# Message-passing network: node blocks of 128, and late projections copied straight into the SBUF node table

### Which function is being tuned?

```python
for l in range(6):
    W = ssp(edge_attr @ mlp_w1[l] + mlp_b1[l]) @ mlp_w2[l] + mlp_b2[l]
    W = W * C[:, None]
    xf = h @ conv_w1[l]                        # the node table of this layer
    msg = xf[src] * W
    agg = segment_sum(msg, dst, num_segments=2500)
    x2 = agg @ conv_w2[l] + conv_b2[l]
    h = h + (ssp(x2) @ lin_w[l] + lin_b[l])
# ssp(x) = softplus(x) - log(2)
```

### Which lines change?

A block is 128 nodes in place of 125, so that the blocks of the SBUF table and the chunks (four blocks each) coincide; there are 20 blocks either way. The two late chunks are copied from PSUM straight into the SBUF table and stored to HBM from there. Only the 12 blocks of the three early chunks (0.79 MB) are loaded from HBM, after the last second product of the layer and before the edge weights of the next. For the first layer the whole table is loaded, ahead of the edge loop. The load inside the edge loop is gone, with its branch. TensorE's first picking of a layer waits also for the copies of all chunks; ScalarE waits for the early stores before the late chunks.

```diff
-BLK = 125
+BLK = P
+EARLY_BLOCKS = EARLY * CH // P
@@ SyncE
-            def node_rows(half, rows_stored, rows_used):
+            in_blocks = table.rearrange("p (b f) -> p b f", f=F)
+
+            def early_rows(half, rows_stored, rows_used):
                 sp.wait_ge(table_in, rows_stored)
                 sp.wait_ge(mm2_done[(U - 1) % M], rows_used)
-                sp.dma_start(table.rearrange("p (b f) -> p b f", f=F), table_blocks[half]).then_inc(node_rows_in, 16)
+                sp.dma_start(in_blocks[:, 0:EARLY_BLOCKS, :], table_blocks[half][:, 0:EARLY_BLOCKS, :]
+                             ).then_inc(node_rows_in, 16)
@@ in the edge loop
-                            if u == M:
-                                with sp.If(k * NIT + it < 1):
-                                    rows_stored = sp.snap(layer * (16 * NCH) + 16 * NCH)
-                                    rows_used = sp.snap(layer * (K * (NIT * J)) + PRIME)
-                                    with sp.If(half > 0):
-                                        node_rows(1, rows_stored, rows_used)
-                                    with sp.Else():
-                                        node_rows(0, rows_stored, rows_used)
@@ around it
+            sp.wait_ge(table_in, 16 * NCH)
+            sp.wait_ge(rec_set, 1)
+            sp.dma_start(in_blocks, table_blocks[0]).then_inc(node_rows_in, 16)
             with sp.Fori(0, L0) as layer:
                 edge_loads(layer)
                 with sp.If(layer < L0 - 1):
+                    rows_stored = sp.snap(layer * (16 * NCH) + (NCH + EARLY) * 16)
+                    rows_used = sp.snap((layer + 1) * (K * (NIT * J)) + PRIME)
+                    with sp.If(sp.snap(layer & 1) > 0):
+                        early_rows(0, rows_stored, rows_used)
+                    with sp.Else():
+                        early_rows(1, rows_stored, rows_used)
                     sp.wait_ge(add_done[(U - 1) % M], (layer + 1) * (K * (NIT * J)) + PRIME)
                     edge_weights(layer + 1)
@@ TensorE, select_rows
                 if u == 0:
                     pe.wait_ge(node_rows_in, layer * 16 + 16)
+                    pe.wait_ge(proj_copied, layer * NCH + NCH + 2)
@@ ScalarE
-            def project(table, d, c, half):
+            def project(table, d, c, half, kept=stage):
                 act.wait_ge(proj_done, table * NCH + d + 1)
-                act.copy(stage[:, c, :], ps_t[d % 2]).then_inc(proj_copied, 1)
-                store(stage[:, c, :], c, table * NCH + d + 1, half)
+                act.copy(kept[:, c, :], ps_t[d % 2]).then_inc(proj_copied, 1)
+                store(kept[:, c, :], c, table * NCH + d + 1, half)
@@ late_chunks
+                act.wait_ge(table_in, layer * (16 * NCH) + (NCH + first) * 16)
...
-                        project(layer + 1, c - 2, c - 2, next_half)
+                        d = c - 2
+                        if d == EARLY and first == 0:
+                            act.wait_ge(table_in, layer * (16 * NCH) + (NCH + EARLY) * 16)
+                        project(layer + 1, d, d, next_half, stage if d < EARLY else in_chunks)
+            in_chunks = table.rearrange("p (c n) -> p c n", c=NCH)
```

More of the change, by code:

```diff
@@ L473, in _ @@
             K = load_passes(sp)
-            def node_rows(half, rows_stored, rows_used):
+            in_blocks = table.rearrange("p (b f) -> p b f", f=F)
+            def early_rows(half, rows_stored, rows_used):
                 sp.wait_ge(table_in, rows_stored)
                 sp.wait_ge(mm2_done[(U - 1) % M], rows_used)
-                sp.dma_start(table.rearrange("p (b f) -> p b f", f=F), table_blocks[half]).then_inc(node_rows_in, 16)
+                sp.dma_start(in_blocks[:, 0:EARLY_BLOCKS, :], table_blocks[half][:, 0:EARLY_BLOCKS, :]
+                             ).then_inc(node_rows_in, 16)
             def edge_loads(layer):
-                half = sp.snap(layer & 1)
                 with sp.Fori(0, K) as k:
```

### What did one profiled run look like?

One profiled execution on the slowest core, in us unless ns is written; L12 is line 12 of the kernel. 1 busy time (PEld: TensorE's weight loads), 2 busy tenths in 40 slices (PEclk: granted clock), 3 DMA queues, 4 the chain that ended last, 5 costly groups with the idle time before them and its releaser, 6 DMA issues.

```text
span 6614.4 us, 88744 instructions
## 1 busy us (share of the span) xinstructions
PE 4747.3 (72%) x24575; PEld 3518.9 (53%) x24576; DVE 3031.3 (46%) x8088; ACT 2181.3 (33%) x3585; POOL 3001.4 (45%) x3159
## 2 busy tenths in 40 slices
PE   0267777777777777677777777877777767777789
PEld 0255555555555555555555555655555555555544
DVE  3235445444445445444454444544444544444532
ACT  0133333333333333333333333333333333333322
POOL 5534444534445445444444545444454444454400
PEclk5687778877778878777777777877787777777799
DMA  4353323322323333233333333333333232333300
GB/s 155 102 165 89 83 84 90 87 85 83 88 82 92 88 88 90 84 86 86 85 90 83 88 87 89 91 85 88 87 87 86 85 91 81 85 89 87 85 14 9
DMA packets 341102, 574.92 MB, mean 87 GB/s; under 512 B 95082, under 2 KB 133428, under 8 KB 339124
## 3 DMA queue, kind: packets, MB, share of 16 engines
q1 hardware_dynamic: 218700, 357.07, 17.7%
q0 software_dynamic: 100160, 203.51, 12.0%
q10 hardware_dynamic: 21928, 11.64, 0.6%
HBM read 524.00 MB, written 47.93 MB: 86 GB/s over the span
## 4 chain that ended last, share of the span: by engine, by line
PE 39%; another core or an unknown queue 28%; DVE 11%; issue 10%; DVEq 4%; ACT 3%; POOL 2%; DMA 2%; SPq 0%; ACTq 0%; POOLq 0%
PE ps_w L654 9%; PE ps_h L747 8%; PE ps_a L669 7%; PE ps_a L666 4%; PE ps_pair L857 3%; PE ps_pair L681 2%; POOL permuted L539 2%; DVE ex_msg L1370 2%; DVEq L332 2%; PE ps_a L643 1%; DVE aggT L1351 1%; DVE phot L1330 1%; ACT ps_w L987 1%; DVE pair_hot L1420 1%
## 5 line engine op out<-in xcount | busy, mean ns | idle before, releaser
L564 POOL DMA_INDIRECT rows<-node_table,src_all x2982 | 2828.9, 949 | 3050.5 <-DVE ex_msg L1370 1862.1
L654 PEld LDWEIGHTS ps_w<-edge_w,hid 128*128 128x128 f32 x8064 | 1306.6, 237 | 1212.9 <-issue 1212.0
L654 PE MATMUL ps_w<-edge_w,hid 128*128 128x128 f32 x8064 | 1364.3, 324 | 660.8 <-ACT ps_w L987 405.8
L1513 DVE SCALAR_TENSOR_TENSOR hid<-xc,ps_h 128x512 f32<-128x512 f32 x1008 | 690.2, 685 | 1978.1 <-remote 1491.7
L1022 ACT ACTIVATE xc<-ps_h 128x512 f32<-128x512 f32 x1008 | 601.5, 597 | 2550.2 <-remote 1322.6
L747 PE MATMUL ps_h<-buffers,edge_w 112*128 112x512 f32 x2016 | 1319.2, 742 | 120.1 <-DVE hid L1513 87.6
L669 PE MATMUL ps_a<-hot,ex_msg 128*128 128x32 f32 x6048 | 926.6, 301 | 388.9 <-DVE aggT L1358 199.8
L669 PEld LDWEIGHTS ps_a<-hot,ex_msg 128*128 128x128 f32 x6048 | 860.5, 219 | 441.0 <-issue 429.7
L987 ACT COPY ps_w<-seed_rows 128x512 f32<-128x512 f32 x1008 | 591.9, 587 | 451.6 <-DVE ex_msg L1370 373.9
L1024 ACT ACTIVATE xc<-xc,half_col 128x512 f32<-128x512 f32 x1008 | 727.6, 722 | 33.1
L1370 DVE TENSOR_TENSOR ex_msg<-ps_w,rows 128x512 f32<-128x512 f32 x756 | 517.9, 685 | 11.2 <-issue 9.9
(11 more groups left out here) (226 smaller groups left out, 2834.6 us busy)
## 6 DMA issues: line engine op xcount, KB each, us to landing
buffers<-in_attr SPq DMA_DIRECT2D x756, 224.0 KB
buffers<-src_select SPq DMA_DIRECT2D x252, 256.0 KB
buffers<-attr_permuted SPq DMA_DIRECT2D x252, 224.0 KB
rows<-node_table,src_all POOLq DMA_INDIRECT x2982
src_select<-ex_msg SPq DMA_DIRECT2D x42, 256.0 KB, 3.2
attr_permuted<-ex_msg SPq DMA_DIRECT2D x42, 224.0 KB, 2.7
permuted<-aggT SPq DMA_DIRECT2D x7, 1248.0 KB, 17.2
hid<-permuted SPq DMA_DIRECT2D x42, 208.0 KB, 3.8
```

Source lines behind the costliest of these rows:

```text
L564: pool.indirect_dma_start(out=rows[:, use % RS, t * F:(t + 1) * F], out_offset=None, in_=table_d[half][:, :], in_offset=bass.IndirectOffse ...
L654: mm = pe.matmul(ps_w[u % 2][:, t * F:(t + 1) * F], hid[:, u % 2, t * P:(t + 1) * P], edge_w[:, EW_W2:EW_W2 + F], start=False, stop=(t == ...
L1513: dve.scalar_tensor_tensor(out=hid[:, i % 2, :], in0=xc[:, i % 2, :], scalar=LOG_MAX, in1=ps_h[i % 2][:, :], op0=ALU.min, op1=ALU.max).the ...
```

### How fast was the old version?

| | |
|---|---|
| median of 3 runs | 6632.35 us (6596.21 to 6638.42) |
| the profiled execution | 6617.81 us, span 6614.4 us |
| granted TensorE clock, mean | 0.78 |
| PE (TensorE matmul) busy | 4747.3 us, 72% |
| VectorE, ScalarE, GpSimd busy | 46%, 33%, 45% |
| chain that ended last | PE 39%, "another core or an unknown queue" 28%, DVE 11%, issue 10%, DMA 2% |

### What was predicted before the run?

The prediction took TensorE and waits with unnamed releasers to bound most of a layer; 0 to 5 us less in each of six layers, likeliest 12 us, took 6632 to about 6620 us. It forecast 6616 us, range 6560 to 6655 us.

### What happened to the run time?

Change in run time: +87.9%.

The kernel after takes 12437.10 us (median of 10 runs, 12401.93 to 12478.34), the kernel before on the same chip 6617.74 us (10 runs). The ratio is 1.879, with a 95% interval of 1.876 to 1.883: 88% slower, 5819 us more. The prediction was 6616 us.

The account below looks back on a forecast made before the run.

Parts of the forecast that it names:

- The change touches none of that: Over most of a layer, TensorE and waits with no nameable releaser hold the kernel; the change leaves these alone.
- The layer boundary, five times, and the first layer's start: The only places where the change was said to act; 0 to 5 us gained for each of six layers.
- The picking starts 1 to 3 us earlier at a boundary: At the boundary, 6.8 us from load issue to picking leave the picking's chain; 1 to 3 us taken as gain.
- Most of that gain is absorbed by VectorE's 17 us stop behind the boundary: VectorE stands still 17.25 us, until about 4 us behind GpSimd's gather burst; if tied to it, earlier gains are absorbed.
- The sum of 0 to 30 us less, likeliest 12 us: Whole kernel: 0 to 5 us less for each of six layers, from 6632 us to about 6620 us.
- The strongest way to be slower, 4% longer unnamed waits, 6705 us: Moved load and changed instruction stream lengthen unnamed waits, 28% of the chain; 4% more is 75 us, giving 6705 us.
- A chance of 0.09 for slower: Whole kernel: chance given to a time slower by over 1%.
- The load as cause of the 17 us stop, 6530 us: Behind the boundary, the table load might cause the 17 us stop, which would vanish: 6 times 17 us, 6530 us.

### Why was the prediction wrong: a second pass over all edges?

**The main cause.** The new block size makes every one of the six layers run over its edges twice. With the kernel before and only the block size edited, from 125 to 128 nodes (and one signal to a semaphore that nothing uses), the time is 12480.86 us, against 6664.43 us without it on that chip, and the gathers double from 2982 to 5964. With the whole change, but the limit on a tile's span raised from 128 to 256 destinations so that the kernel makes one pass (the share of 53 edges behind the window is left out), the time is 6659.28 us, 0.9988 of the kernel before (0.9967 to 1.0010).

**How three nodes in a block do that.** 2500 nodes in blocks of 125 are 20 full blocks. In blocks of 128 there are also 20, but the last holds only 2500 - 19 * 128 = 68 nodes. The sorted part of the edges, 18,884 of them, goes over destinations 1929 to 2499. Inside a source block they stay in the order of the destinations and are cut into tiles of 128 edges, so a block with fewer edges spreads each tile over more destinations. Worked out from the inputs in the way in which the kernel sorts them:

| nodes in a block | edges in the last block | widest span of a tile | tiles that span 128 or more | measured |
|---|---|---|---|---|
| 125 | 1069 | 98 | none | 6664.43 us |
| 127 | 706 | 121 | none | 6672.31 us, one pass |
| 128 | 568 | 150 | 3 of 159 (139, 149, 150) | 12480.86 us, two passes |

The window for a sorted tile is 128 destinations wide. The widest span of all sorted tiles sets the number of passes, passes = span // 128 + 1, and it is one number for the whole program: three tiles of the last block, with 53 edges of 82,500 outside their windows, cause a second pass over all 168 groups in each layer. For almost all groups that pass adds zeros. It costs what the first does: 962 us after 975 us in the first layer, with the engines as busy (TensorE 705 and 704 us).

**The account of the 5819 us.** The two profiled executions are 5850.5 us apart (spans of 12464.9 and 6614.4 us). Counted from the instruction that sets a pass's windows to the first product of a late chunk behind the edges, the six second passes take 5660 us, 929 to 955 us each. The six first passes, with the handover to the second, take 85 us more than the passes of before. The five boundaries, from that first late product to the next setting of windows, take 105 us more, 37 us each in place of 16 (28 with blocks of 128 alone): three more late chunks, and the moved load, which here waits for the stores of these chunks and holds up the edge weights behind it. The start and the tail cancel (16 us less, 16 us more). Taken alone, two parts are small. The kernel before without early chunks takes 25 us more (10 to 39), and the whole change in one pass takes 8 us less than the kernel before (22 less to 7 more). They can't simply be added up, as the moved load costs nothing visible in one pass and holds up each boundary of the kernel after.

**Point by point.**

- *"The change touches none of that", of the waits and products that hold the kernel inside a layer.* This step failed. It took the block size for a matter of addresses in the table. The block size is an input of the sort, the sort sets the tiles' spans, and the spans set the number of passes. The prediction never asked what is computed from the number that changed; both numbers of blocks being 20 hid that the blocks became unequal.
- *The layer boundary, five times, and the first layer's start, as the only places where the change acts.* Wrong for the same reason: of 5850 us between the two profiled executions 5660 us are second passes, and 105 us lie at the boundaries.
- *The picking starts 1 to 3 us earlier at a boundary.* Right in mechanism with one pass, and at the low end of the size: the first picking of a layer comes 20.0 us after the first late product in the mean of five boundaries, for 21.1 us before, and no DMA ends its wait. In the kernel after, with two passes, it does not hold: the picking comes 40.4 to 42.7 us behind the first late product, for 32.8 to 34.6 us with blocks of 128 alone.
- *Most of that gain is absorbed by VectorE's 17 us stop behind the boundary, if that stop ends with the burst of 24 gathers that GpSimd issues there.* The outcome fits: with one pass the stop ends 49.5 us after the first late product in the mean of the last four boundaries, for 49.0 us before, and in the 8 us less of the whole time no gain clear of zero is left. The reason given for it is not shown. At these four boundaries the stop ends 4.0 to 4.2 us behind the last gather of the burst before and 3.0 to 4.6 us with the change in one pass, but at the first boundary 0.7 us behind it before, and with the change 9.3 us ahead of it (a burst of 28 gathers there). In the kernel after it ends between 3.5 us ahead of the last gather's end and 0.7 us behind it, so at two of its five boundaries the stop is over while the burst still runs. What releases it stays open.
- *The sum of 0 to 30 us less, likeliest 12 us.* Held to one pass, the change measured 8 us less, not clear of zero. As a statement on that part it held. The forecast of 6616 us is 4 us below the sum's own 6620 us, for which no reason is given.
- *The strongest way to be slower, 4% longer unnamed waits, 6705 us.* It named a drift of the waits and not a jump in the amount of work; the true price was 67 times the 87 us that separate 6705 from 6618 us. A chance of 0.09 for slower had no ground, as the condition for two passes was in the code and the spans could have been counted from the inputs.
- *The load as cause of the 17 us stop, 6530 us.* The stops stay without it: 13.2 and 12.3 us in that place, and 12.3 to 18.8 us at the five boundaries.

**What the page could and could not say.** Shares of busy time are 72%, 46%, 34% and 47% after, 72%, 46%, 33% and 45% before; only counts and absolute times tell the two kernels apart. The Trainium skill, Perfetto Trace Analysis, Identifying the Most-Contended Engine, holds that occupancy of VectorE, ScalarE and GpSimd is also a fair measure of how near they are to their roofline. The rows here bound that: VectorE is 46% occupied in both kernels, while in the later one half of its edge work is a pass that adds almost nothing. Occupancy tells how busy an engine is, not whether its work is needed.

### What carries over to other kernels?

When a tile, block or chunk constant changes, list everything that is derived from it before looking at the moved copies, above all quantities that are computed from the data at run time and set loop counts or branches; a size that no longer divides the problem leaves a short last block, and a maximum over all tiles lets that one block set the work of all. When a time jumps by a factor, compare instruction counts and the mean duration of one first: counts doubled with equal durations mean more trips, not slower ones. A layout change that needs aligned blocks avoids this cost if the short block's tiles stay inside the window, or if the window is made wide enough for them; neither was tried here as a repair. A load whose wait stands ahead of other loads in one engine's program hands that wait on to them: the moved load costs nothing visible while the stores it waits for are early, and holds up the edge weights when these stores are late.

### What did the hardware show unexpectedly?

With the table load moved out of the loop, the long stops of VectorE behind a layer's start stay (15.1 to 17.2 us before, 12.3 to 18.8 us with the change in one pass), with a releaser that the profile cannot name. They fall together with a 30 us burst of 24 gathers (1.25 us from one to the next). At the last four boundaries with one pass they end 3 to 5 us behind the burst, but in the kernel after they last 19.3 to 21.8 us and end from 3.5 us ahead of its end to 0.7 us behind it; the cause is open.

Making three of five chunks early is worth 25 us in all (10 to 39), although it makes each boundary some 11.7 us shorter up to the first edge product, 70 us for six layers. Some 45 us of that is paid elsewhere, most likely inside the loop, which no run isolates.
